# Another order of work in a cross-attention and ternary feed-forward kernel, with the up weights' factor folded away

## The chip, the cores and the metric

The kernel runs on one core of a Trainium2 chip. The metric is the device time of one execution in microseconds, the median over several. "Span" is the time from the first to the last instruction of one profiled execution; some time lies around it.

## What is computed

```python
x = x + mha(layernorm(x), ctx, ctx)          # 16 heads, 4 x 256 queries, 64 keys, causal from the end
n = layernorm(x)
h = silu(bit_linear(n, w_gate)) * bit_linear(n, w_up)      # 256 -> 1024
h = ln_weight * h * rsqrt(mean(h * h) + 1e-6)
x = x + bit_linear(h, w_down)                # 1024 -> 256

def bit_linear(x, w):
    s = 127 / clip(max|x| per row, 1e-5);  qx = clip(round(x * s), -128, 127) / s
    t = 1 / clip(mean|w|, 1e-5);           qw = clip(round(w * t), -1, 1) / t
    return qx @ qw.T
```

The output has 1024 rows of 256 values. The first 192 queries of each batch see only masked keys, so their attention is the mean of the context; the last 64 take a true softmax.

## The kernel before

All operations are written out by hand for each engine, as a queue in program order, and tied by semaphores. An engine does its queue strictly in that order, so the position of a call in its queue is the subject here. The 1024 rows are 8 blocks (`t` = 0 to 7) of 128 rows; two blocks form a group (`g` = 0 to 3). Names that the text uses:

**Prologue.** DMA brings the context, x and the three weight matrices, each in two halves. TensorE does four sets of attention `scores` (small matmuls of 32 rows by 64 columns). VectorE's `soften` masks them and takes the negative maximum, and TensorE's `centre` adds it; ScalarE's `exp` follows. For each weight matrix (GATE, UP, DOWN) ScalarE's `abs_sum` takes the sum of absolute values, TensorE's `mean` adds over partitions, VectorE's `weight_scale` makes mean and reciprocal. `scale_weight` then multiplies a half by the reciprocal and adds a rounding constant (on ScalarE and VectorE for GATE, on ScalarE and GpSimd for UP, on GpSimd twice for DOWN, L367), GpSimd's `round_weight` (L373) takes the constant off, TensorE's `w_fill` (L984) transposes eight blocks, and `weight_t` clips the result to the ternary weights (ScalarE for one half with Sign, L475; VectorE for the other). The rows of x pass through `rows_rstd` and `normalise` (GpSimd, L338 to L353), `quantise_rows` (VectorE, L683), `scale_rows`, `x_fill` (TensorE) and `rows_t`.

**Main stage.** For each block: `project(GATE, t)` and `project(UP, t)` (TensorE, L1033), `silu(t)` (ScalarE, L516), `hidden(t)` (VectorE, L739: up product times a factor times silu), `weigh_h(t)` (GpSimd, L383: times the norm's weight), `square(t)` (ScalarE, L525: the row's sum of squares), `rms(t)` (GpSimd, three small operations from L388), `largest(t)` (VectorE, L747), `denominator`, `invert`, then `scale_h(t)` (ScalarE, L544), `h_fill(t)`, `h_out(t)`, `down(t)` (TensorE, L1060) and `finish(t)`. `row_factors(g)` (ScalarE, L508) makes the factors of gate and up for a group. The attention's weighted values (`p_fill`, `p_out`, `weigh`, `attend`) run in between. TensorE has a single pair of PSUM banks for each of gate and up, so a projection waits for the silu or hidden of the block before.

**Ring.** Transposes and means go through two PSUM banks in turn, in the order of the list `FILLS`; a fill waits until the reader of the fill two before it is done. `warm(n)` is n matmuls of zeros, 128x512 (L899). `project(..., idle=n)` puts n of them ahead.

The wait of the down weights' fill for both rounded halves is L978:

```python
pe.wait_ge(wt_ready, 2 * m + 2 - (k if m < DOWN else 0))
```

Of the kernel before, what the change touches and what calls it, by code (L numbers as in the profile page):

```python
# [5 lines left out]
ALU = mybir.AluOpType  # L6
# [7 lines left out]
P = 128  # L14
# [12 lines left out]
def xattn_bitnet_ffn(nc: bass.Bass, x: bass.AP, ctx_kv: bass.AP, w_gate: bass.AP, w_up: bass.AP,  # L27
# [27 lines left out]
    FILLS = ["kT", "qT", "mean0", "mean1", "w01", "w00", "xA", "w11", "w10", "mean2", "p0", "xB", "p1", "p2",  # L55
# [4 lines left out]
    with ExitStack() as stack:  # L60
# [48 lines left out]
        cgu = sb("cgu", [P, 2, T])  # L109
# [75 lines left out]
        cgu_ready = sem("cgu_ready")  # L185
# [102 lines left out]
        def _(pool):  # L288
# [95 lines left out]

            def rms(t):

                pool.wait_ge(sq_ready, t + 1)
                pool.tensor_scalar(msq[:, t:t + 1], sumsq[:, t:t + 1], 1.0 / I, RMS_EPS,  # L388
                                   ALU.mult, ALU.add).then_inc(rms_step, 1)
                pool.wait_ge(rms_step, t + 1)  # L390
                pool.tensor_tensor(den2[:, t, 1:2], msq[:, t:t + 1], half[:, 0:1], ALU.pow).then_inc(rms_ready, 1)  # L391
                pool.wait_ge(rms_ready, 2 * t + 1)
                pool.tensor_scalar(floor_h[:, t:t + 1], den2[:, t, 1:2], QUANT_EPS / QMAX, 0.0,
                                   ALU.mult, ALU.add).then_inc(rms_ready, 1)
# [12 lines left out]
            round_weight(GATE, 0, wra_ready, 1)  # L407
            scale_weight(UP, 1)
            round_weight(UP, 1, wrp_ready, 1)
            round_weight(UP, 0, wra_ready, 2)  # L410
            scale_rows(0)
            scale_rows(1)
            scale_weight(DOWN, 1)
            scale_weight(DOWN, 0)
            weigh_h(0)
            rms(0)
            round_weight(DOWN, 1, wrp_ready, 2)
            weigh_h(1)
# [20 lines left out]
        def _(act):  # L439
# [62 lines left out]
            def row_factors(g):  # L502

                a, n = GROUPS[g]
                act.wait_ge(wsc_ready, 4)
                act.wait_ge(sx_ready, g + 1)
                for m in (GATE, UP):
                    act.activation(cgu[:, m, a:a + n], inv_s[:, a:a + n], ACT.Copy,  # L508
                                   scale=wmean[:, m:m + 1]).then_inc(cgu_ready, 1)

            def silu(k):
                act.wait_ge(g_ps, k + 1)
                act.wait_ge(cgu_ready, 2 * group_of(k) + 2)
                if k >= 2:
                    act.wait_ge(us_ready, k - 1)
                act.activation(sg[:, k % 2, :], gate_ps[:, :], ACT.Silu,  # L516
                               scale=cgu[:, 0, k:k + 1]).then_inc(silu_ready, 1)
# [42 lines left out]
            abs_sum(UP, 1)  # L560
            exp(0)
            scale_weight(UP)
# [3 lines left out]
            abs_sum(DOWN, 0)  # L566
            weight_t(UP)
            abs_sum(DOWN, 1)
            exp(3)
            row_factors(0)  # L570
            load_table(ACT.Silu, 1)
            silu(0)
            silu(1)
            p_out(0)
            square(0)
            square(1)
            row_factors(1)
            silu(2)
# [4 lines left out]
            silu(3)  # L583
            square(2)
            scale_rows(2)
            weight_t(DOWN)
            h_out(0)
            rows_t(2)
            scale_h(1)
            square(3)  # L590
            row_factors(2)
            silu(4)
            h_out(1)
            scale_h(2)
            silu(5)
            scale_rows(3)
            square(4)
            rows_t(3)
            scale_h(3)
            square(5)  # L600
            row_factors(3)
            silu(6)
# [13 lines left out]
        def _(dve):  # L616
# [42 lines left out]
            def weight_scale(m):  # L659
                filled(dve, f"mean{m}")  # L660
                dve.tensor_scalar(wmean[:, m:m + 1], bank(f"mean{m}")[:, 0:1], QUANT_EPS, None,
                                  ALU.max).then_inc(wsc_ready, 1)
                dve.wait_ge(wsc_ready, 2 * m + 1)
                dve.reciprocal(wscale[:, m:m + 1], wmean[:, m:m + 1]).then_inc(wsc_ready, 1)  # L664

# [66 lines left out]
            def hidden(t):  # L732

                dve.wait_ge(u_ps, t + 1)
                dve.wait_ge(silu_ready, t + 1)
                if t >= 3:
                    dve.wait_ge(sq_ready, t - 2)
                    dve.wait_ge(hw_ready, t - 2)
                dve.scalar_tensor_tensor(us[:, t % 3, :], up_ps[:, :], cgu[:, 1, t:t + 1], sg[:, t % 2, :],  # L739
                                         ALU.mult, ALU.mult).then_inc(us_ready, 1)  # L740
# [20 lines left out]
            def down_factor(t):  # L761
                dve.wait_ge(rec_ready, t + 1)
                dve.wait_ge(wsc_ready, 5)
                dve.tensor_scalar(cd[:, t:t + 1], den2[:, t, 0:1], wmean[:, DOWN:DOWN + 1], rec2[:, t, 1:2],  # L764
# [46 lines left out]
            soften(1)  # L811
            weight_scale(UP)
            soften(2)
            quantise_rows(0)
            soften(3)
            weight_t(GATE)
            rows_t(0)
            weight_t(UP)
            quantise_rows(1)
            weight_scale(DOWN)  # L820
            hidden(0)
# [63 lines left out]
        def _(pe):  # L885
# [180 lines left out]
            scores(1)  # L1066
            scores(2)
            scores(3)
            centre(0)
            mean(UP)  # L1070
# [4 lines left out]
            warm(2, y_ready, 2)  # L1075
# [77 lines left out]
```

## Time and profile before

| | us |
|---|---|
| median of 2 runs | 79.49 (79.28 to 79.69) |
| the profiled execution | 80.03 |
| its span | 78.2 |

The granted clock of TensorE was 0.93 of full speed over the span. In the rows further down, the engines are PE (TensorE's matmuls), PEld (its weight loads), DVE (VectorE), ACT (ScalarE) and POOL (GpSimd). L12 is line 12 of the kernel. A row of a timeline has start, duration, engine, line, operation, what is written and read, and the count of instructions that it merges; in square brackets stands the idle time of the engine before it and what ended it. Durations of neighbours on one engine can overlap a little, so that the distance from one start to the next is the price in a full queue.

### The profile page before, as it was taken

What the parts mean: (1) busy time and instruction counts of PE and PEld (TensorE: products, weight loads), DVE (VectorE), ACT (ScalarE), POOL (GpSimd) and SP (SyncE); (2) the same over time, 40 slices, a digit from 0 to 9 for tenths busy, and PEclk for the clock granted to TensorE, in tenths of its full rate; (3) what the DMA queues carried; (4) which work ended last, traced back from release to release, by engine and by line L of the source; (5) the groups of instructions that cost most, each with busy time, mean ns of one, the idle gap of its engine ahead of it and who ended that gap; (6) DMA issues with size and microseconds to landing.
All of it is one profiled execution on the core that took longest, in us unless ns stands there. A gap on an engine that the chain in (4) does not pass through costs nothing. (4 is left out here: it accounts for less than half of the span.)

```text
span 78.2 us, 1461 instructions
## 1 busy us (share of the span) xinstructions
PE 60.5 (77%) x470; PEld 37.0 (47%) x475; DVE 53.7 (69%) x124; ACT 53.3 (68%) x82; POOL 52.9 (68%) x97
## 2 busy tenths in 40 slices
PE   3989327999998898699665964977998898357960
PEld 1325106995653745246233862722835364346910
DVE  1004595981399471649877499879999899997920
ACT  0706068690449999389999179999999999558000
POOL 5874859994099019487999899988998588930000
PEclk9999997555559999999999999999999999999998
DMA  0799999995000000000000000000010110010442
GB/s 0 217 234 316 362 347 338 270 383 212 10 0 0 0 0 0 0 4 0 4 0 13 0 0 0 0 0 0 12 63 17 50 63 4 0 67 0 99 110 69
DMA packets 5415, 6.38 MB, mean 82 GB/s; under 512 B 416, under 2 KB 5024, under 8 KB 5408
## 3 DMA queue, kind: packets, MB, share of 16 engines
q1 hardware_dynamic: 4672, 5.64, 23.5%
q10 hardware_dynamic: 736, 0.66, 3.3%
q8 instruction: 4, 0.07, 0.3%
q14 instruction: 3, 0.02, 0.1%
HBM read 5.24 MB, written 1.05 MB: 80 GB/s over the span
## 5 line engine op out<-in xcount | busy, mean ns | idle before, releaser
L383 POOL TENSOR_TENSOR hw<-us,lnw 128x1024 f32<-128x1024 f32 (+1 forms) x8 | 17.8, 2231 | 2.4 <-DVE us L739 1.3
L1033 PE MATMUL wide<-w_t,n_xt 128*128 128x512 bf16 x63 | 16.3, 380 | 2.3 <-ACT sg L516 1.0
L739 DVE SCALAR_TENSOR_TENSOR us<-wide,cgu,sg 128x1024 f32<-128x1024 f32 x8 | 10.2, 1279 | 3.7 <-ACT sg L516 3.7
L899 PE MATMUL wide<-zeros 128*128 128x512 bf16 x27 | 9.1, 464 | 2.9 <-ACT sg L516 1.4
L1033 PEld LDWEIGHTS wide<-w_t,n_xt 128*128 128x128 bf16 x64 | 5.5, 98 | 10.4 <-ACT sg L516 2.0
L516 ACT ACTIVATE sg<-wide,cgu 128x1024 f32<-128x1024 f32 x8 | 8.9, 1115 | 1.9 <-PE wide L1033 1.6
L747 DVE TENSOR_REDUCE hmax<-hw 128x1 f32<-128x1024 f32 x8 | 9.7, 1211 | 0.6 <-POOL hw L383 0.6
L544 ACT ACTIVATE hr<-hw,rec 128x1024 f32<-128x1024 f32 (+1 forms) x8 | 8.8, 1094 | 1.7 <-DVE rec L759 1.7
L1060 PE MATMUL acc<-w_t,n_ht 128*128 128x256 bf16 x64 | 8.1, 272 | 0.8 <-DVE n_ht L773 0.8
L525 ACT ACTIVATE junk<-us 128x1024 f32<-128x1024 f32 x8 | 8.4, 1057 | 0.0
L462 ACT ACTIVATE junk<-wraw 128x1024 f32<-128x1024 f32 x6 | 6.3, 1053 | 2.9 <-DMA wraw<-in_L_ffn_w_gate_dram 2.6
L1060 PEld LDWEIGHTS acc<-w_t,n_ht 128*128 128x128 bf16 x64 | 6.0, 97 | 2.7 <-issue 1.5
L1043 PE MATMUL ring<-ident,hr 128*128 128x128 f16 x64 | 4.9, 219 | 2.4 <-ACT hr L544 2.4
L373 POOL TENSOR_SCALAR wtern<-wraw 128x1024 bf16<-128x1024 f32 x6 | 6.2, 1043 | 0.2
L899 PEld LDWEIGHTS wide<-zeros 128*128 128x128 bf16 x31 | 3.1, 111 | 6.8 <-issue 2.5
L1043 PEld LDWEIGHTS ring<-ident,hr 128*128 128x128 f16 x64 | 4.1, 98 | 3.4 <-issue 2.9
L367 POOL TENSOR_SCALAR wraw<-wraw,wscale 128x1024 f32<-128x1024 f32 x3 | 3.3, 1117 | 2.8 <-DVE wscale L664 2.8
L353 POOL TENSOR_SCALAR xn<-ys,negmean,rstd 128x256 f32<-128x256 f32 x8 | 4.9, 617 | 0.4
L984 PE MATMUL ring<-identb,wtern 128*128 128x128 bf16 x48 | 3.8, 229 | 1.7 <-POOL wtern L373 1.7
L984 PEld LDWEIGHTS ring<-identb,wtern 128*128 128x128 bf16 x48 | 3.2, 105 | 3.6 <-ACT p_t L484 1.9
L938 PE MATMUL acc<-k_bd,q_t 32*64 32x128 f32 x32 | 3.3, 365 | 2.0 <-ACT q_t L555 2.0
L391 POOL TENSOR_TENSOR den<-msq,half 128x1 f32<-128x1 f32 x8 | 4.3, 544 | 0.7
(96 smaller groups left out, 121.1 us busy)
## 6 DMA issues: line engine op xcount, KB each, us to landing
wraw<-in_L_ffn_w_gate_dram SPq DMA_DIRECT2D x2, 512.0 KB, 7.7
wraw<-in_L_ffn_w_up_dram SPq DMA_DIRECT2D x2, 512.0 KB, 9.9
wraw<-in_L_ffn_w_down_dram SPq DMA_DIRECT2D x2, 512.0 KB, 8.5
xs<-in_x_dram SPq DMA_DIRECT2D x1, 512.0 KB, 6.4
lnw<-in_L_ffn_ln_weight_dram SPq DMA_DIRECT2D x1, 512.0 KB, 9.6
out_dram<-xs SPq DMA_DIRECT2D x4, 128.0 KB, 1.7
xs<-in_x_dram SPq DMA_DIRECT2D x3, 128.0 KB, 7.8
ctxs<-in_ctx_dram ACTq DMA_DIRECT2D x1, 256.0 KB, 3.4
```

The costliest lines, as they stand in the source:

```text
L383: pool.tensor_tensor(hw[:, t % 3, 0:n], us[:, t % 3, 0:n], lnw[:, 0:n], ALU.mult).then_inc(hw_ready, 1)
L462: act.activation(junk[:, k, 0:n], wraw[m][:, n * k:n * (k + 1)], ACT.Abs, accum_out=absum[:, 2 * m + k:2 * m + k + 1]).then_inc(abs_ready, 1)
L516: act.activation(sg[:, k % 2, :], gate_ps[:, :], ACT.Silu, scale=cgu[:, 0, k:k + 1]).then_inc(silu_ready, 1)
L525: act.activation(junk[:, t % 2, :], us[:, t % 3, :], ACT.Square, accum_out=sumsq[:, t:t + 1]).then_inc(sq_ready, 1)
L544: act.activation(hr[:, t % 2, 0:n], hw[:, t % 3, 0:n], ACT.Copy, bias=MAGIC16, scale=rec2[:, t, 0:1]).then_inc(hr_ready, 1)
L739: dve.scalar_tensor_tensor(us[:, t % 3, :], up_ps[:, :], cgu[:, 1, t:t + 1], sg[:, t % 2, :], ALU.mult, ALU.mult).then_inc(us_ready, 1)
L747: dve.tensor_reduce(hmax[:, t:t + 1], hw[:, t % 3, :], AX.X, ALU.max, apply_absolute_value=True).then_inc(hmax_ready, 1)
L899: pe.matmul(y_ps[1], zeros[:, 0:P], zeros[:, :], start=True, stop=True)
L984: last = pe.transpose(dst[:, P * j:P * (j + 1)], wtern[m][:, at:at + P], identb[:, :])
L1033: last = pe.matmul(ps[:, 512 * j:512 * (j + 1)], n_xt[:, t, h, :], w_t[m][:, h, 512 * j:512 * (j + 1)], start=(h == 0), stop=(h == HH - 1))
L1043: last = pe.transpose(dst[:, P * c:P * (c + 1)], low16(hr[:, t % 2, P * c:P * (c + 1)]), ident16[:, :])
L1060: last = pe.matmul(acc_ps[t % 2][:, 0:D], n_ht[:, t % 2, c, :], w_t[DOWN][:, c, :], start=(c == 0), stop=(c == C - 1))
```

## The change

It does four things.

1. *Factors.* The up matrix' mean is no longer put into a factor of `hidden`. `row_factors` makes only the gate's factor; `hidden` multiplies by the row's own scale alone. The RMS norm that follows takes the factor out again: `rms` multiplies the sum of squares by the squared up mean over 1024 and the floor by the up scale, both from the new `up_factors` on GpSimd; the down factor takes down mean times up mean, a new small VectorE operation in `weight_scale(DOWN)`.
2. *Prologue.* On TensorE two zero matmuls stand behind each of scores 1, 2 and 3, `mean(UP)` ahead of the centrings, `project(UP, 0)` and `project(GATE, 1)` ahead of `mean(DOWN)`. On ScalarE the down sums, `scale_weight(UP)`, the exps, the table load for Silu and `weight_t(UP)` change places, and the second down sum stands behind `silu(0)`. On VectorE and GpSimd the quantising and scaling of the first rows come earlier; `weight_scale(DOWN)` stands behind `hidden(0)`, and GpSimd's down scalings behind `rms(0)`.
3. *Main stage.* ScalarE's silus stand ahead of squares and scalings.
4. *Zero matmuls.* Those ahead of `project(GATE, 1)` and `project(GATE, 5)` are gone.

The diff, without the declarations of the new tensors and semaphores:

```diff
-    FILLS = [..., "w11", "w10", "mean2", "p0", "xB", "p1", "p2",
+    FILLS = [..., "w11", "w10", "mean2", "xB", "p0", "p1", "p2",
...
+            def up_factors():
+
+                pool.wait_ge(wsc_ready, 4)
+                pool.tensor_scalar(up_sq[:, :], wmean[:, UP:UP + 1], wmean[:, UP:UP + 1], 1.0 / I,
+                                   ALU.mult, ALU.mult).then_inc(upc_ready, 1)
+                pool.tensor_scalar(up_floor[:, :], wscale[:, UP:UP + 1], QUANT_EPS / QMAX, 0.0,
+                                   ALU.mult, ALU.add).then_inc(upc_ready, 1)
+
             def rms(t):
 
+                pool.wait_ge(upc_ready, 2)
                 pool.wait_ge(sq_ready, t + 1)
-                pool.tensor_scalar(msq[:, t:t + 1], sumsq[:, t:t + 1], 1.0 / I, RMS_EPS,
+                pool.tensor_scalar(msq[:, t:t + 1], sumsq[:, t:t + 1], up_sq[:, 0:1], RMS_EPS,
...
             round_weight(GATE, 0, wra_ready, 1)
+            scale_rows(0)
             scale_weight(UP, 1)
             round_weight(UP, 1, wrp_ready, 1)
             round_weight(UP, 0, wra_ready, 2)
-            scale_rows(0)
             scale_rows(1)
+            up_factors()
+            weigh_h(0)
+            rms(0)
             scale_weight(DOWN, 1)
             scale_weight(DOWN, 0)
-            weigh_h(0)
-            rms(0)
+            weigh_h(1)
             round_weight(DOWN, 1, wrp_ready, 2)
-            weigh_h(1)
             round_weight(DOWN, 0, wrp_ready, 3)
...
-                for m in (GATE, UP):
-                    act.activation(cgu[:, m, a:a + n], inv_s[:, a:a + n], ACT.Copy,
-                                   scale=wmean[:, m:m + 1]).then_inc(cgu_ready, 1)
+                act.activation(cg[:, a:a + n], inv_s[:, a:a + n], ACT.Copy,
+                               scale=wmean[:, GATE:GATE + 1]).then_inc(cg_ready, 1)
...
             abs_sum(UP, 1)
+            abs_sum(DOWN, 0)
+            scale_weight(UP)
             exp(0)
-            scale_weight(UP)
             weight_t(GATE)
             exp(1)
             exp(2)
-            abs_sum(DOWN, 0)
+            exp(3)
+            load_table(ACT.Silu, 1)
             weight_t(UP)
+            row_factors(0)
+            silu(0)
             abs_sum(DOWN, 1)
-            exp(3)
-            row_factors(0)
-            load_table(ACT.Silu, 1)
-            silu(0)
             silu(1)
             p_out(0)
+            row_factors(1)
             square(0)
+            silu(2)
             square(1)
-            row_factors(1)
-            silu(2)
             p_out(1)
             p_out(2)
             scale_h(0)
             p_out(3)
             silu(3)
+            weight_t(DOWN)
+            scale_rows(2)
             square(2)
-            scale_rows(2)
-            weight_t(DOWN)
+            rows_t(2)
+            row_factors(2)
             h_out(0)
-            rows_t(2)
+            silu(4)
             scale_h(1)
             square(3)
-            row_factors(2)
-            silu(4)
+            silu(5)
             h_out(1)
             scale_h(2)
-            silu(5)
             scale_rows(3)
+            row_factors(3)
+            rows_t(3)
             square(4)
-            rows_t(3)
+            silu(6)
             scale_h(3)
             square(5)
-            row_factors(3)
-            silu(6)
             scale_h(4)
             silu(7)
...
+                if m == DOWN:
+                    dve.tensor_scalar(up_down[:, 0:1], wmean[:, DOWN:DOWN + 1], wmean[:, UP:UP + 1], None,
+                                      ALU.mult).then_inc(updown_ready, 1)
...
             soften(1)
+            quantise_rows(0)
             weight_scale(UP)
             soften(2)
-            quantise_rows(0)
             soften(3)
             weight_t(GATE)
             rows_t(0)
+            quantise_rows(1)
             weight_t(UP)
-            quantise_rows(1)
+            hidden(0)
             weight_scale(DOWN)
-            hidden(0)
             rows_t(1)
...
             scores(1)
+            warm(2, y_ready, 2)
             scores(2)
+            warm(2, y_ready, 2)
             scores(3)
+            warm(2, y_ready, 2)
+            mean(UP)
             centre(0)
-            mean(UP)
             centre(1)
             w_fill(GATE, 1)
             w_fill(GATE, 0)
             centre(2)
-            warm(2, y_ready, 2)
+            centre(3)
             x_fill(0)
             w_fill(UP, 1)
             w_fill(UP, 0)
-            centre(3)
             project(GATE, 0)
+            project(UP, 0)
+            project(GATE, 1)
             mean(DOWN)
-            project(UP, 0)
+            x_fill(1)
             p_fill(0)
-            x_fill(1)
-            project(GATE, 1, idle=2)
             project(UP, 1)
...
             down(0)
+            project(UP, 4)
+            project(GATE, 5)
             h_fill(1)
-            project(UP, 4)
-            project(GATE, 5, idle=2)
             project(UP, 5)
```

## Rows read from the trace of the kernel before

**Rows 1.** The page's first part: busy us, share of the span, instructions.
```profile
PE 60.5 (77%) x470; PEld 37.0 (47%) x475; DVE 53.7 (69%) x124; ACT 53.3 (68%) x82; POOL 52.9 (68%) x97
```

**Rows 2.** Busy time by stretch: stretch, length, engines, granted clock, DMA share, GB/s.
```profile
12.80:13.00 0.20, 0.20 (x7) 0.20 (x4) 0.00 (x0) 0.20 (x2) 0.20 (x1) 0.68 1.11 348
...
23.00:23.20 0.20, 0.20 (x5) 0.20 (x4) 0.20 (x1) 0.00 (x0) 0.20 (x1) 0.72 0.00 0
...
56.00:60.00 4.00, 3.53 (x29) 2.06 (x29) 3.84 (x7) 4.00 (x9) 3.83 (x4) 1.00 0.10 33
```

**Rows 3.** The timeline of GpSimd.
```profile
29.93 2.21 POOL L367 TENSOR_SCALAR wraw<-wraw,wscale 128x1024 f32<-128x1024 f32 x2
...
33.48 2.37 POOL L383 TENSOR_TENSOR hw<-us,lnw 128x1024 f32<-128x1024 f32 x1 [1.34 <-DVE us L739]
...
36.23 0.19 POOL L388 TENSOR_SCALAR msq<-sumsq 128x1 f32<-128x1 f32 x1 [0.37 <-ACT junk L525]
...
40.74 1.05 POOL L373 TENSOR_SCALAR wtern<-wraw 128x1024 bf16<-128x1024 f32 x1
...
62.90 2.37 POOL L383 TENSOR_TENSOR hw<-us,lnw 128x1024 f32<-128x1024 f32 x1 [1.04 <-issue]
```

**Rows 4.** The timeline of VectorE.
```profile
44.25 0.69 DVE L683 TENSOR_REDUCE amax<-xn 128x2 f32<-128x512 f32 x1 [0.97 <-POOL xn L353]
...
45.62 1.28 DVE L739 SCALAR_TENSOR_TENSOR us<-wide,cgu,sg 128x1024 f32<-128x1024 f32 x1
...
59.55 1.22 DVE L747 TENSOR_REDUCE hmax<-hw 128x1 f32<-128x1024 f32 x1
...
61.47 1.28 DVE L739 SCALAR_TENSOR_TENSOR us<-wide,cgu,sg 128x1024 f32<-128x1024 f32 x1 [0.28 <-ACT sg L516]
```

**Rows 5.** The timeline of TensorE's matmuls.
```profile
1.25 4.02 PE L899 MATMUL wide<-zeros 128*128 128x512 bf16 x9 [1.25 <-DVE zeros L636]
...
12.17 1.33 PE L938 MATMUL acc<-k_bd,q_t 32*64 32x128 f32 x16 [1.98 <-ACT q_t L555]
...
14.37 1.33 PE L938 MATMUL acc<-k_bd,q_t 32*64 32x128 f32 x10
...
18.11 2.08 PE L947 MATMUL acc<-negmax,ident 128*128 128x512 f32 x2
19.98 0.85 PE L965 MATMUL ring<-absum,fillN 128*128 128x1 f32 x4
...
27.00 1.08 PE L947 MATMUL wide<-negmax,ident 128*128 128x512 f32 x2
27.92 1.03 PE L1033 MATMUL wide<-w_t,n_xt 128*128 128x512 bf16 x4
...
41.94 0.61 PE L984 MATMUL ring<-identb,wtern 128*128 128x128 bf16 x8 [1.66 <-POOL wtern L373]
42.39 1.03 PE L1033 MATMUL wide<-w_t,n_xt 128*128 128x512 bf16 x4
```

**Rows 6.** The timeline of ScalarE.
```profile
28.47 0.59 ACT L479 ACTIVATE probs<-wide 128x512 f32<-128x512 f32 x1
28.94 0.48 ACT L508 ACTIVATE cgu<-inv_s,wmean 128x2 f32<-128x2 f32 x2
29.44 1.28 ACT L446 ACT_TABLE_LOAD   x1
...
30.84 1.10 ACT L516 ACTIVATE sg<-wide,cgu 128x1024 f32<-128x1024 f32 x1
33.50 1.11 ACT L516 ACTIVATE sg<-wide,cgu 128x1024 f32<-128x1024 f32 x1 [1.56 <-PE wide L1033]
...
34.99 1.06 ACT L525 ACTIVATE junk<-us 128x1024 f32<-128x1024 f32 x1
...
45.42 0.91 ACT L492 ACTIVATE xn<-xn,s_x 128x256 f32<-128x256 f32 x2 [2.13 <-DVE s_x L688]
46.23 1.00 ACT L475 ACTIVATE w_t<-ring 128x1024 bf16<-128x1024 bf16 x1
```

More of the change, by code:

```diff
@@ L52, in xattn_bitnet_ffn @@
     GATE, UP, DOWN = range(3)
-    FILLS = ["kT", "qT", "mean0", "mean1", "w01", "w00", "xA", "w11", "w10", "mean2", "p0", "xB", "p1", "p2",
+    FILLS = ["kT", "qT", "mean0", "mean1", "w01", "w00", "xA", "w11", "w10", "mean2", "xB", "p0", "p1", "p2",
              "p3", "w20", "w21", "h0", "xC", "h1", "h2", "xD"]
@@ L108, in xattn_bitnet_ffn @@
         s_x = sb("s_x", [P, T])
-        cgu = sb("cgu", [P, 2, T])
+        cg = sb("cg", [P, T])
+        up_sq = sb("up_sq", [P, 1])
+        up_floor = sb("up_floor", [P, 1])
+        up_down = sb("up_down", [P, 1])
         n_xt = sb("n_xt", [P, T, HH, P], BF16)
@@ L184, in xattn_bitnet_ffn @@
         sx_ready = sem("sx_ready")
-        cgu_ready = sem("cgu_ready")
+        cg_ready = sem("cg_ready")
+        upc_ready = sem("upc_ready")
+        updown_ready = sem("updown_ready")
         nxtd_ready = sem("nxtd_ready")
@@ L392, in rms @@
                 pool.wait_ge(rms_ready, 2 * t + 1)
-                pool.tensor_scalar(floor_h[:, t:t + 1], den2[:, t, 1:2], QUANT_EPS / QMAX, 0.0,
+                pool.tensor_scalar(floor_h[:, t:t + 1], den2[:, t, 1:2], up_floor[:, 0:1], 0.0,
                                    ALU.mult, ALU.add).then_inc(rms_ready, 1)
@@ L504, in row_factors @@
                 a, n = GROUPS[g]
-                act.wait_ge(wsc_ready, 4)
+                act.wait_ge(wsc_ready, 1)
                 act.wait_ge(sx_ready, g + 1)
-                for m in (GATE, UP):
-                    act.activation(cgu[:, m, a:a + n], inv_s[:, a:a + n], ACT.Copy,
-                                   scale=wmean[:, m:m + 1]).then_inc(cgu_ready, 1)
+                act.activation(cg[:, a:a + n], inv_s[:, a:a + n], ACT.Copy,
+                               scale=wmean[:, GATE:GATE + 1]).then_inc(cg_ready, 1)
             def silu(k):
                 act.wait_ge(g_ps, k + 1)
-                act.wait_ge(cgu_ready, 2 * group_of(k) + 2)
+                act.wait_ge(cg_ready, group_of(k) + 1)
                 if k >= 2:
@@ L516, in silu @@
                 act.activation(sg[:, k % 2, :], gate_ps[:, :], ACT.Silu,
-                               scale=cgu[:, 0, k:k + 1]).then_inc(silu_ready, 1)
+                               scale=cg[:, k:k + 1]).then_inc(silu_ready, 1)
             def square(t):
@@ L738, in hidden @@
                     dve.wait_ge(hw_ready, t - 2)
-                dve.scalar_tensor_tensor(us[:, t % 3, :], up_ps[:, :], cgu[:, 1, t:t + 1], sg[:, t % 2, :],
+                dve.scalar_tensor_tensor(us[:, t % 3, :], up_ps[:, :], inv_s[:, t:t + 1], sg[:, t % 2, :],
                                          ALU.mult, ALU.mult).then_inc(us_ready, 1)
@@ L762, in down_factor @@
                 dve.wait_ge(rec_ready, t + 1)
-                dve.wait_ge(wsc_ready, 5)
-                dve.tensor_scalar(cd[:, t:t + 1], den2[:, t, 0:1], wmean[:, DOWN:DOWN + 1], rec2[:, t, 1:2],
+                dve.wait_ge(updown_ready, 1)
+                dve.tensor_scalar(cd[:, t:t + 1], den2[:, t, 0:1], up_down[:, 0:1], rec2[:, t, 1:2],
                                   ALU.mult, ALU.mult).then_inc(cd_ready, 1)
```

## The prediction

> **What bounds the kernel now.** I read the page first, for the shares of the engines [rows 1]: TensorE's matmuls are busy 77% of the span, VectorE 69%, ScalarE and GpSimd 68% each. No engine is full over the whole span, so I cut the span into stretches [rows 2]. From 56 to 60 us VectorE works 3.84 of 4.00 us, ScalarE 4.00 and GpSimd 3.83: in the main stage three engines are full together, and what has to be found is which of them hands the delay on. The chain of waits gives little here, since it names only the end of the run. So I followed the timelines of single engines.
>
> GpSimd is the one that is late at the two places that count [rows 3]. Its queue runs with no gap but 0.37 us from the weighing of block 0 at 33.48 to the end of the normalisations of group 2. VectorE's row maximum of that group starts right then, at 44.25, after 0.97 us of idling for just that [rows 4], and `hidden(3)`, at 45.62, stands behind it. The same again later: `largest(5)` starts at 59.55, when GpSimd's weighing of block 5 is done, and `hidden(6)` at 61.47 stands behind `largest(5)`. GpSimd then idles 1.04 us at 62.90 [rows 3], but this is no spare time that a late GpSimd could use up: it waits there for `hidden(6)`, which waited for GpSimd. From 33 us on the loop is weighing on GpSimd, maximum and next `hidden` on VectorE, weighing.
>
> In front of the main stage stands another chain: TensorE (scores, mean, centring, transposes), then ScalarE's exps, table load and `silu(0)` at 30.84. TensorE's clock was granted at the lower level, 1.2 GHz, from 12.9 to 23.1 us [rows 2], after TensorE had stood idle for 1.98 us before the first scores [rows 5] and then run small score matmuls. Hence the prices in that stretch: a centring step starts 1.87 us before what follows it at the lower level (18.11 to 19.98) and 0.92 at the upper one (27.00 to 27.92) [rows 5].
>
> **The change, part by part.** *Six zero matmuls among the scores.* At the lower level one costs 4.02 / 9 = 0.45 us with its end [rows 5], about 0.43 in a row, so 6 x 0.43 = 2.6 us on TensorE. Scores 1 to 3 took 18.11 - 14.37 = 3.74 us, so they and the zeros end at 20.7. The mean of the up weights now stands ahead of `centre(0)` and starts at 20.7 instead of 19.98: the up scale is 0.7 us later. `centre(0)` starts at 20.7 + 0.7 = 21.4 instead of 18.11, and most of it is at the lower level: it ends at 23.2. Then, at the upper level, come `centre(1)` 0.92, two weight fills 0.9 (8 transposes are 42.39 - 41.94 = 0.45) and two centrings. With 0.1 more for each centring's wait this gives 27.2 for the last. The two other readings of the clock are priced below.
>
> *ScalarE's prologue.* Both down sums and one factor leave the way to `silu(0)`: one sum goes into the idle time before the up scale, the other behind `silu(0)`. What is left after the last centring is `exp(3)` 0.5, table load and its small operation 30.84 - 29.44 = 1.40, the up weights' sign 0.92 (as from 46.23 to the operation behind it, less than its own 1.00) and one factor of 0.25 (two took 29.44 - 28.94 = 0.50) [rows 6]: 27.2 + 3.1 = 30.3, and 30.4 with the waits. `silu(0)` is 0.45 us earlier, no more, because the zeros take back most of what the sums give. The work that hid the zeros would have been TensorE's waiting for the up mean; they are longer than it by the 0.7 above.
>
> *GpSimd's order.* Silu start to weighing start is 33.48 - 30.84 = 2.64, so `weigh_h(0)` starts at 33.05. The two down scalings (2.21 us for both) ran at 29.93 to 32.1, wholly inside GpSimd's wait for `hidden(0)` [rows 3]. They now stand behind `rms(0)`, since the down sum itself runs only after `silu(0)` and its mean only after `project(GATE, 1)`. There nothing covers them. `rms(0)` waits for `square(0)` on ScalarE: `silu(0)` ends at 31.5, `project(GATE, 1)` takes 1.03 (its two zeros are gone), `silu(1)` ends at 33.7, `p_out(0)` waits for a fill behind the down mean until 34.0 and takes 0.5, then a factor of 0.25, then 1.06 for the square [rows 6]: 35.9, so `rms(0)` starts at 36.0 instead of 36.23. From there all of GpSimd's queue is the old one plus the scalings: -0.2 + 2.2 = +2.0. The weights' rounding ends at 43.8 instead of 41.8 (40.74 + 1.05), the normalisations at 46.2, and `hidden(3)` moves from 45.62 to 47.6. At `hidden(6)` the wait of 0.28 for `silu(6)` goes, as that silu now stands ahead of a square and a scaling [rows 4]: -0.3. Total +1.7 us.
>
> *TensorE's gap.* Behind the rounding of the down weights stand their fill, and behind that `project(UP, 3)`, `h_fill(0)` and the attention's matmuls. TensorE waited 1.66 us there, to 41.94 [rows 5]. Now `p_fill(3)` ends near 39.7 and the fill starts at 43.8: a gap of 4.1 us, and the clock had fallen at 12.9 after a gap of about half that. If it falls here, the fill, the projection, the second fill and `h_fill(0)` (0.45 + 0.87 + 0.45 + 0.45 = 2.2) take 2.2 us more at worst; 0.9 of it is covered, because `hidden(3)` stands at 47.6 anyway, so `attend` is 1.3 us late at most. VectorE has some waits for GpSimd behind that, which take up a part. Bounds 0 and +1.3; I take +0.3, as the old gap of 1.66 did no harm and the new one is uncertain in length.
>
> *At nothing.* Four up factors leave ScalarE (0.25 each), which had gaps of 1.56 and 2.13 us in the main stage [rows 6]. That engine is not the late one, so they bring nothing; without that cover they would give at most 1.0. Two small GpSimd operations (`up_factors`, about 0.2 each) fall in the wait for `hidden(0)`; if that wait went they would cost 0.5. One small VectorE operation per run and the changed scalars cost 0 to 0.2, covered by VectorE's waiting for `project(UP, 1)`. The silus in front of squares make `silu(2)`, `silu(4)` and `silu(6)` earlier, and `hidden` doesn't follow, as it waits for GpSimd's products. The zeros taken out ahead of `GATE, 1` are in the sum, those ahead of `GATE, 5` stood in a wait.
>
> Sum: +1.7 + 0.3 = +2.0 us against the profiled execution's 80.03 (span 78.2 and 1.8 around it), which is 0.54 above the median of the runs shown, 79.49. So 79.5 + 2.0 = 81.5.
>
> **The rivals.**
> *The clock comes back early.* The zeros use the whole array, and might bring the upper level back near 19.7 instead of 23.1. The last zeros, the mean and two centrings then take half, and `silu(0)` starts at about 28.7, 1.7 us before my walk: 79.5 + 2.0 - 1.7 = 79.8, no change. For: before the rise the array was full for some time. Against: `centre(0)` from 18.11 on, a full array as well, brought no rise by 20. The same result comes if VectorE or ScalarE take up 1.5 us of GpSimd's lateness anywhere. Chance 0.25.
>
> *The clock comes back late.* `centre(0)` starts 3.3 us later than before, and the rise could follow it, to 26 us or so. Three centrings and the fills then run at the lower level: half of 3.4 us, some 1.4 us with what ScalarE hides. 82.9. Chance 0.13.
>
> *ScalarE sets the pace (the other side).* If the main stage waits for silus more than for weighing, ScalarE's gaps of 1.56 and 2.13 and three factors (0.75) go and one sum (1.04) comes in: -3.4 us, 76.1. It decides if GpSimd, in spite of its 2.2 us more, has its products ready before `silu(3)` and `silu(5)`. For: ScalarE is full from 56 to 60. Against: the waits at 44.25 and 59.55 are for GpSimd. Chance 0.08.
>
> *Table loads.* The down sum uses Abs, and now runs after the load for Silu. In this trace Sign runs after that load with no further one, at 46.23 [rows 6]; Abs never does. If it needs one, then two loads of 1.28 come between `silu(0)` and `silu(1)`: 81.5 + 2.6 = 84.1. The Trainium skill (ScalarE: Activation LUTs, section "Table sets: the hidden batching unit") says that cheap functions, Abs among them, are in every set, by which this costs nothing; the trace agrees for Sign alone. The same page ("What ACT_TABLE_LOAD costs") gives about 2.66 us for a switch with its drain, by which the rival would stand at 86.8; this trace shows 1.40 from a load's start to the next operation's. Chance 0.04.
>
> **How the numbers follow.** My own case has 0.50 and a range of its own of 80.6 to 82.4 (the gap's term from 0 to 1.3, the prologue 0.5 either way). Faster by over 2% (below 77.9; about what a measurement of this kernel can tell from no change) is the ScalarE case, 0.08. Slower by over 2% (above 81.1) is the part of mine above that, 0.37, the late clock 0.13 and the loads 0.04: 0.54. The rest, 0.13 of mine and 0.25, is 0.38. The range 79.3 to 83.0 leaves out the ScalarE case, the loads and a little of either end.
>
> **What would show it.** Right: the clock low from 12.9 to about 23; `silu(0)` at 30.2 to 30.7; GpSimd's two down scalings after `rms(0)`, with no gap around them; the weights' rounding ending near 43.8; a TensorE gap of some 4 us ahead of the down fill; VectorE's maximum of group 2 at about 46.2 with a wait for GpSimd before it. Wrong: `silu(0)` before 29.5, a maximum of group 2 before 45, or a wait of `hidden` for a silu after that; a third table load. If GpSimd's lateness at `hidden(3)` is there and the end is not late, then the step from `hidden(3)` to the end has failed, not the prologue.

## The result and the profile after

| | us |
|---|---|
| changed kernel, median of 11 runs | 86.87 (84.13 to 88.67) |
| kernel before, median of 10 runs beside it | 79.47 (79.17 to 81.25) |
| ratio to before, 95% interval | 1.063 (1.056 to 1.070) |
| the profiled execution, and its span | 83.57, 81.8 |

The change makes the kernel 6% slower by the ratio and 9% by the medians; the forecast was 2.5%, and the time lies outside the range. The ratio compares the shortest executions of each kernel with each other, and most executions of the changed kernel are longer than those: a second set (below) gave 86.92 and a ratio of 1.112 (1.098 to 1.125).

GpSimd's timeline of the changed kernel, beside [rows 3]:

```profile
33.78 2.37 POOL L388 TENSOR_TENSOR hw<-us,lnw 128x1024 f32<-128x1024 f32 x1 [2.71 <-DVE us L756]
...
36.92 0.27 POOL L402 TENSOR_SCALAR msq<-sumsq,up_sq 128x1 f32<-128x1 f32 x1 [0.78 <-ACT junk L539]
...
38.28 2.21 POOL L372 TENSOR_SCALAR wraw<-wraw,wscale 128x1024 f32<-128x1024 f32 x2
...
42.78 2.06 POOL L378 TENSOR_SCALAR wtern<-wraw 128x1024 bf16<-128x1024 f32 x2
...
65.50 0.27 POOL L402 TENSOR_SCALAR msq<-sumsq,up_sq 128x1 f32<-128x1 f32 x1 [1.13 <-ACT junk L539]
```

The two down scalings (38.28) stand bare between `rms(0)` and the next weighing, as read ahead. GpSimd runs from 36.92 to the rounding's end at 44.84 without a gap, 1.0 us later than the 43.8 that I had named. New is the last row: `rms(5)` waits 1.13 us for ScalarE.

VectorE, beside [rows 4]:

```profile
22.33 0.16 DVE L675 TENSOR_SCALAR wmean<-ring 128x1 f32<-128x1 f32 x1 [4.36 <-PE ring L982]
...
47.28 0.69 DVE L700 TENSOR_REDUCE amax<-xn 128x2 f32<-128x512 f32 x1 [0.56 <-POOL xn L358]
...
48.81 1.28 DVE L756 SCALAR_TENSOR_TENSOR us<-wide,inv_s,sg 128x1024 f32<-128x1024 f32 x1
...
64.83 1.28 DVE L756 SCALAR_TENSOR_TENSOR us<-wide,inv_s,sg 128x1024 f32<-128x1024 f32 x1
66.79 0.21 DVE L771 TENSOR_SCALAR den<-hmax,floor_h 128x1 f32<-128x1 f32 x1 [0.68 <-POOL floor_h L407]
...
67.91 1.27 DVE L756 SCALAR_TENSOR_TENSOR us<-wide,inv_s,sg 128x1024 f32<-128x1024 f32 x1
...
78.55 0.48 DVE L800 SCALAR_TENSOR_TENSOR xs<-acc,cd,ys 128x256 f32<-128x256 f32 x1 [0.24 <-PE acc L1077]
```

The maximum of group 2 is 3.0 us later than before, and `hidden(3)` 3.2 (48.81 for 45.62). From `hidden(6)` to `hidden(7)` it is 3.1 us instead of 2.4 (63.89 less 61.47 in the kernel before), with a wait of 0.68 for GpSimd between them. The first row shows a wait of 4.36 us for the up mean.

TensorE, beside [rows 5]:

```profile
13.43 1.52 PE L955 MATMUL acc<-k_bd,q_t 32*64 32x128 f32 x16
...
15.84 1.97 PE L955 MATMUL wide<-k_bd,q_t 32*64 32x128 f32 x16
17.75 1.03 PE L916 MATMUL wide<-zeros 128*128 128x512 bf16 x2
18.71 1.97 PE L955 MATMUL wide<-k_bd,q_t 32*64 32x128 f32 x16
20.61 1.03 PE L916 MATMUL wide<-zeros 128*128 128x512 bf16 x2
21.44 0.85 PE L982 MATMUL ring<-absum,fillN 128*128 128x1 f32 x4
22.15 2.97 PE L964 MATMUL acc<-negmax,ident 128*128 128x512 f32 x4
...
44.98 1.01 PE L1001 MATMUL ring<-identb,wtern 128*128 128x128 bf16 x8 [3.85 <-POOL wtern L378]
```

Scores 1 to 3 and the zeros take from 13.43 to 21.44. One set of scores alone takes 1.9 us (15.84 to 17.75), a pair of zeros 0.8 to 1.0. Ahead of the down fill is the gap of 3.85 us, and in it the granted clock falls to 1.2 GHz, from 44.7 to 48.1 us. It falls once more in this execution, from 71.9 to 75.3. And ScalarE, beside [rows 6]:

```profile
31.12 1.11 ACT L530 ACTIVATE sg<-wide,cg 128x1024 f32<-128x1024 f32 x1
32.13 1.05 ACT L477 ACTIVATE junk<-wraw 128x1024 f32<-128x1024 f32 x1
```

`silu(0)` is 0.3 us later than before, not 0.45 earlier. The down sum (32.13, Abs) follows it without a table load. So this profile splits its 4.05 us at the last `finish` (78.55 for 74.50 in the kernel before) into 0.3 before `silu(0)` and 3.8 behind it.

### The profile page after: what moved, and what is told of

The parts are those of the page before. It is cut to its first block, busy times and chain, and to the rows that moved or that the text cites. A ratio compares the mean times of both kernels' runs of the same rounds, so it can differ in the third digit from the quotient of the medians.

```text
span 81.8 us, 1469 instructions
## 1 busy us (share of the span) xinstructions
PE 66.1 (81%) x469; PEld 39.5 (48%) x475; DVE 53.8 (66%) x125; ACT 52.9 (65%) x78; POOL 54.3 (66%) x99
## 4 chain that ended last, share of the span: by engine, by line
POOL 16%; PE 12%; issue 10%; DVE 8%; ACT 7%; DVEq 0%; POOLq 0%; ACTq 0%
DVE us L756 5%; PE acc L1077 5%; POOL hw L388 4%; ACT hr L558 3%; POOL wraw L372 3%; POOL wtern L378 2%; PE wide L1050 2%; PE ring L1060 2%; ACT junk L539 2%; PE wide L916 2%; POOL den L405 2%; DVE hmax L764 1%; ACT sg L530 1%; POOL xn L358 1%; POOL msq L402 1%
## 5 line engine op out<-in xcount | busy, mean ns | idle before, releaser
L756 DVE SCALAR_TENSOR_TENSOR us<-wide,inv_s,sg 128x1024 f32<-128x1024 f32 x8 | 10.2, 1278 | 3.2 <-ACT sg L530 2.2
L916 PE MATMUL wide<-zeros 128*128 128x512 bf16 x27 | 10.2, 508 | 1.7 <-DVE zeros L650 1.3
L530 ACT ACTIVATE sg<-wide,cg 128x1024 f32<-128x1024 f32 x8 | 8.9, 1113 | 1.3 <-PE wide L1050 1.0
L1077 PE MATMUL acc<-w_t,n_ht 128*128 128x256 bf16 x64 | 9.1, 292 | 0.8 <-DVE n_ht L790 0.6
L490 ACT ACTIVATE w_t<-ring 128x1024 bf16<-128x1024 bf16 x3 | 3.0, 1017 | 5.8 <-PE ring L1001 5.8
L483 ACT ACTIVATE wraw<-wraw,wscale 128x1024 f32<-128x1024 f32 x2 | 2.3, 1148 | 5.5 <-DVE wscale L678 5.5
```

The costliest lines, as they stand in the source:

```text
L530: act.activation(sg[:, k % 2, :], gate_ps[:, :], ACT.Silu, scale=cg[:, k:k + 1]).then_inc(silu_ready, 1)
L756: dve.scalar_tensor_tensor(us[:, t % 3, :], up_ps[:, :], inv_s[:, t:t + 1], sg[:, t % 2, :], ALU.mult, ALU.mult).then_inc(us_ready, 1)
L916: pe.matmul(y_ps[1], zeros[:, 0:P], zeros[:, :], start=True, stop=True)
L1077: last = pe.matmul(acc_ps[t % 2][:, 0:D], n_ht[:, t % 2, c, :], w_t[DOWN][:, c, :], start=(c == 0), stop=(c == C - 1))
```

## The experiments

The first three columns below are read from each kernel's own profile: the start of `silu(0)`, the stretch from it to the start of the last `finish` on VectorE (43.66 us in the kernel before, 47.43 in the changed one), and the time at which the clock is back at 2.4 GHz. A profile is a single execution. The stretch was the same to 0.1 us in two profiles of the changed kernel, while `silu(0)` moves with the clock from one execution to the next. Within the stretch the clock stayed at 2.4 GHz in the kernel before, with ScalarE's new order, with the factor folded and in the first run of the new prologue; it also stayed up with the gap filled. In the other profiles it fell for 3 to 10 us in all. The medians come from several rounds, in which that of the kernel before was 79.5 to 80.3.

| kernel | `silu(0)` | stretch | upper clock back at | median of the run |
|---|---|---|---|---|
| before | 30.84 | 43.66 | 23.1 | 79.5 |
| changed | 31.12 | 47.43 | 24.2 | 86.87 |
| before, down scalings late | 30.61 | 45.87 | 22.8 | 82.96 |
| before, ScalarE's new order | 31.60 | 45.71 | 25.0 | 82.25 |
| before, factor folded | 29.84 | 43.94 | 22.5 | 79.86 |
| before, six zeros | 34.97 | 44.33 | 25.8 | 83.38 |
| changed, again | 34.11 | 47.50 | 28.4 | 86.92 |
| changed, twelve zeros | 35.39 | 47.50 | 29.6 | 87.95 |
| changed, no zeros | 27.30 | 47.77 | 20.8 | 82.24 |
| changed, down weights early | 32.64 | 46.93 | 27.2 | 84.79 |
| changed, gap filled | 32.45 | 47.24 | 26.8 | 85.63 |
| changed, main stage of before | 34.33 | 46.44 | 28.6 | 84.54 |
| changed, no zeros, down early | 28.45 | 46.29 | 21.9 | 80.32 |
| the same, square 5 first | 30.01 | 44.43 | 25.1 | 80.02 |
| before, new prologue, no zeros, down early | 30.15 | 43.59 | 25.1 | 77.98 |
| the same again | 28.77 | 44.22 | 22.5 | 78.71 |
| the same, factor folded | 28.63 | 44.01 | 23.5 | 78.22 |

**The down scalings alone, in the kernel before.**

```diff
             scale_rows(1)
-            scale_weight(DOWN, 1)
-            scale_weight(DOWN, 0)
             weigh_h(0)
             rms(0)
+            scale_weight(DOWN, 1)
+            scale_weight(DOWN, 0)
+            weigh_h(1)
             round_weight(DOWN, 1, wrp_ready, 2)
-            weigh_h(1)
```

> The kernel before, with one edit: GpSimd's two down scalings stand behind rms(0) instead of in its wait for hidden(0); everything else as before. If GpSimd's queue carries the lateness through the main stage, the normalisation of group 2 ends about 2 us later (46.3 instead of 44.2 us), hidden(3) starts at 47.5 to 48, and the run is 1.6 to 2.8 us longer than before (81.1 to 82.3). If ScalarE or VectorE sets the pace of the main stage, the 2.2 us vanish in GpSimd's slack: less than 0.5 us.

GpSimd and then VectorE of this kernel:

```profile
33.25 2.38 POOL L383 TENSOR_TENSOR hw<-us,lnw 128x1024 f32<-128x1024 f32 x1 [3.52 <-DVE us L739]
...
37.20 2.22 POOL L367 TENSOR_SCALAR wraw<-wraw,wscale 128x1024 f32<-128x1024 f32 x2
39.38 2.36 POOL L383 TENSOR_TENSOR hw<-us,lnw 128x1024 f32<-128x1024 f32 x1
41.72 2.06 POOL L373 TENSOR_SCALAR wtern<-wraw 128x1024 bf16<-128x1024 f32 x2
```

```profile
46.23 0.69 DVE L683 TENSOR_REDUCE amax<-xn 128x2 f32<-128x512 f32 x1 [0.57 <-POOL xn L353]
...
47.60 1.28 DVE L739 SCALAR_TENSOR_TENSOR us<-wide,cgu,sg 128x1024 f32<-128x1024 f32 x1
```

82.96 us, a ratio of 1.037 (1.000 to 1.073), by the median a little above what I expected. The stretch grew by 2.21 us, and the two scalings take 2.22: all of it passes through GpSimd's queue to the end, though they were only moved past one wait. GpSimd's idle time before `weigh_h(0)` is now 3.52 and was 1.34. The edit also puts `weigh_h(1)` ahead of the first rounding, as in the changed kernel; that leaves the length of GpSimd's queue as it is. TensorE waited 3.87 us ahead of the down fill in this run, and the clock fell from 43.4 to 46.7 us, with nothing left over in the stretch for it.

**ScalarE's order alone, in the kernel before** (lines from `p_out(0)` to `square(5)` as in the diff of the change, no other edit).

> The kernel before with ScalarE's main-stage order of the changed kernel (silus ahead of squares and scalings) and nothing else. If GpSimd paces the stage, earlier silus bring nothing, and square(5) behind silu(6) makes rms(5) late, which VectorE's denominator(5) ahead of hidden(7) waits for: 0.4 to 1.2 us longer. If ScalarE paces it: 1 us or more shorter.

GpSimd and VectorE of it, around blocks 5 to 7:

```profile
64.65 0.19 POOL L388 TENSOR_SCALAR msq<-sumsq 128x1 f32<-128x1 f32 x1 [2.18 <-ACT junk L525]
```

```profile
63.12 1.28 DVE L739 SCALAR_TENSOR_TENSOR us<-wide,cgu,sg 128x1024 f32<-128x1024 f32 x1
65.77 0.21 DVE L754 TENSOR_SCALAR den<-hmax,floor_h 128x1 f32<-128x1 f32 x1 [1.37 <-POOL floor_h L393]
...
66.89 1.27 DVE L739 SCALAR_TENSOR_TENSOR us<-wide,cgu,sg 128x1024 f32<-128x1024 f32 x1
```

82.25 us, a ratio of 1.035 (1.013 to 1.057); the stretch is 2.05 longer. `rms(5)` waits 2.18 us for `square(5)`, which stands behind `silu(6)` now; `denominator(5)` waits 1.37 us for `rms(5)`; and `hidden(7)` stands behind `denominator(5)` in VectorE's queue: 3.77 us from `hidden(6)` to `hidden(7)` for 2.42. That is 1.35 of the 2.05; another 0.36 is there by `rms(0)` (5.75 us behind `silu(0)` for 5.39), as `square(0)` has the two factors of `row_factors(1)` ahead of it. A further 0.53 comes between `hidden(3)` and `hidden(6)`, and 0.19 comes off behind `hidden(7)`; I did not follow these two to one operation. The mechanism was expected, its size was under-stated.

**The factor folded, in the kernel before** (every order kept, `up_factors()` behind `scale_rows(1)`).

> The kernel before with the up factor folded into the norm, every order kept. Two of the three operations of each rms take a value per row in place of a constant and took 0.07 us more each in the changed kernel: about 0.15 per rms on GpSimd, 0.8 us over the five or six that stand on the path; ScalarE is relieved by 0.25 us per group, which shows only if it paces the stage. So 0.3 to 1.0 us longer by GpSimd's queue, up to 1 us shorter by ScalarE's.

The operation that makes the mean square, in this kernel's groups on GpSimd (busy, mean ns, idle before):

```profile
L402 POOL TENSOR_SCALAR msq<-sumsq,up_sq 128x1 f32<-128x1 f32 x8 | 2.1, 266 | 1.1 <-ACT junk L539 0.5
```

It took 231 ns on average in the kernel before: 0.19 us for seven of the eight blocks, 0.51 for the last. The stretch grew 0.28 us, while the whole run shows no difference: 79.86 us, ratio 0.985 (0.969 to 1.002). The fold is neither a cost nor a gain that can be measured in the run.

**The six zeros, in the kernel before.**

```diff
             scores(1)
+            warm(2, y_ready, 2)
             scores(2)
+            warm(2, y_ready, 2)
             scores(3)
+            warm(2, y_ready, 2)
```

> The kernel before with the six zero matmuls among the scores and nothing else. If the zeros push the centrings back and with them the return of TensorE's clock, silu(0) starts 1 to 3.5 us later than 30.8 and the run is as much longer (80.5 to 83). If they are covered by ScalarE's own work before silu(0), or bring the clock back sooner, the run stays within 0.5 us of before.

TensorE of it:

```profile
13.94 1.97 PE L938 MATMUL acc<-k_bd,q_t 32*64 32x128 f32 x16
15.84 1.03 PE L899 MATMUL wide<-zeros 128*128 128x512 bf16 x2
16.80 1.97 PE L938 MATMUL wide<-k_bd,q_t 32*64 32x128 f32 x16
18.71 1.03 PE L899 MATMUL wide<-zeros 128*128 128x512 bf16 x2
19.67 1.97 PE L938 MATMUL wide<-k_bd,q_t 32*64 32x128 f32 x16
21.57 1.03 PE L899 MATMUL wide<-zeros 128*128 128x512 bf16 x2
22.40 1.92 PE L947 MATMUL acc<-negmax,ident 128*128 128x512 f32 x2
```

83.38 us, a ratio of 1.053 (1.039 to 1.068), more than my whole forecast from this one edit, and more than the 80.5 to 83 expected here. The rows are those of an execution of 84.93 us; there `silu(0)` came 4.1 us later than in the kernel before. The clock also fell from 53.2 to 56.5 us, and the stretch is 0.67 us longer. From the first of these rows to the first centring it is 8.46 us, where the kernel before took 3.74 for the same scores (14.37 to 18.11) [rows 5]: 4.72 more. The six zeros explain 2.75 of it (0.96, 0.96 and 0.83 for the pairs). The other 1.97 is the scores themselves: each set takes 1.90 us between zeros, 5.71 for three, for 3.74. In the kernel before, the matmuls of one set start between those of the next, as its TensorE timeline shows:

```profile
15.29 0.48 PE L938 MATMUL wide<-k_bd,q_t 32*64 32x128 f32 x2
15.49 0.42 PE L938 MATMUL acc<-k_bd,q_t 32*64 32x128 f32 x2
15.56 0.42 PE L938 MATMUL wide<-k_bd,q_t 32*64 32x128 f32 x2
15.71 0.42 PE L938 MATMUL acc<-k_bd,q_t 32*64 32x128 f32 x2
```

"acc" is set 1, "wide" sets 2 and 3. The sets use different 32 rows of the array, and their matmuls overlap where nothing that uses the whole array stands between them. That it is the overlap which is lost, and not a cost of the zeros' own, agrees with set 0, which always stands alone: at the lower clock, with no zeros near, it took 1.90 us too (11.95 to 13.85, in the changed kernel's second profile below). The Trainium skill (TensorEngine Tiling (Array Packing), section "Overview") has the array's smaller tiles as independent ones; the 3.74 us against 5.71 agree with that.

**The changed kernel again, and with twelve zeros.** The second has `warm(4, y_ready, 2)` in place of each `warm(2, ...)`.

> The changed kernel once more, with a profile of its own. Its executions lie at 83.6 to 88.7 us while the stretch from silu(0) to the last finish was 47.4 us in the one profiled. If the rest of that spread lies in the prologue, in how late TensorE's clock comes back, a profile of a longer execution shows the return at 26 us or later and silu(0) at 32.5 to 35, with the stretch behind it still 47 to 48. If it lies in the tail, silu(0) stays near 31 and the stretch is longer.

> The changed kernel with four zeros behind each of scores 1 to 3 instead of two. If zeros only take TensorE's time at the lower level, the six more cost up to 2.6 us: silu(0) at 33.5 to 37 and the run at 87 to 90. If, being dense enough now, they bring the clock back while the scores still run (before 20 us), everything behind them runs at the upper level and silu(0) starts at 29 to 31: 82 to 85.

The stretch of the changed kernel's second profile in which the clock rises (the column behind the engines is the granted clock, 0.50 below and 1.00 above, and 0.75 where it changes in the middle), then its TensorE and ScalarE:

```profile
28.20:28.60 0.40, 0.40 (x8) 0.40 (x7) 0.00 (x0) 0.01 (x1) 0.00 (x0) 0.75 0.00 0
```

```profile
11.95 1.97 PE L955 MATMUL acc<-k_bd,q_t 32*64 32x128 f32 x16 [1.42 <-ACT q_t L569]
13.85 1.01 PE L982 MATMUL ring<-absum,fillN 128*128 128x1 f32 x4
14.79 1.97 PE L955 MATMUL acc<-k_bd,q_t 32*64 32x128 f32 x16
...
17.65 1.97 PE L955 MATMUL wide<-k_bd,q_t 32*64 32x128 f32 x16
19.56 1.03 PE L916 MATMUL wide<-zeros 128*128 128x512 bf16 x2
20.52 1.97 PE L955 MATMUL wide<-k_bd,q_t 32*64 32x128 f32 x16
...
23.25 0.85 PE L982 MATMUL ring<-absum,fillN 128*128 128x1 f32 x4
23.96 3.76 PE L964 MATMUL acc<-negmax,ident 128*128 128x512 f32 x4
```

```profile
34.11 1.11 ACT L530 ACTIVATE sg<-wide,cg 128x1024 f32<-128x1024 f32 x1
```

This execution took 86.94 us. Its stretch is 47.50, the same as in the first to 0.07; `silu(0)` is 3.0 us later. So the usual time of the changed kernel is 3.3 us lost in the prologue (34.11 for 30.84) and 3.8 behind it, and the first profile happened to catch an early return of the clock. Twelve zeros gave 87.95 us, 1.0 more than the 86.92 of this set, with the clock back at 29.6: denser zeros bring it back no sooner. In every profile in the table the upper level came back 2 to 7 us after the first centring began, so a late first centring goes with a late clock. It does not set the time alone: with the first centring at 18.11 in both, the clock was back at 23.1 us in the kernel before and at 25.0 with ScalarE's new order. What decides within those 2 to 7 us stays open.

**The zeros taken out of the changed kernel.**

> The changed kernel without the six zero matmuls among the scores, nothing else. If they only delay the up mean and centre(0), the up scale is ready some 2 us earlier (20.5 instead of 22.7), silu(0) starts 0.7 to 1.5 us earlier, and the run is as much shorter. If they help the clock to come back, it comes back later without them and silu(0) is no earlier: no gain, or a loss of up to 1 us.

82.24 us, a ratio of 1.042 (1.030 to 1.054). `silu(0)` starts at 27.30, 3.5 us ahead of the kernel before and 3.8 ahead of the changed kernel's first profile, where I expected 0.7 to 1.5: the zeros cost more than their own length, and here the clock was back at 20.8. In this execution the prologue's new order is a gain once the zeros are gone. The stretch is 47.77, so the main stage's loss is not the prologue's.

**Down weights early, and the gap filled, in the changed kernel.** The first puts `abs_sum(DOWN, 1)` beside `abs_sum(DOWN, 0)`, `mean(DOWN)` ahead of `project(UP, 0)`, `weight_scale(DOWN)` ahead of `hidden(0)` and the scalings ahead of `weigh_h(0)`. The second:

```diff
             p_fill(3)
+            pe.wait_ge(us_ready, 3)
+            for _ in range(12):
+                pe.matmul(up_ps[:, 0:512], zeros[:, 0:P], zeros[:, :], start=True, stop=True)
             w_fill(DOWN, 0)
```

> The changed kernel with the down weights prepared early again: the second down sum beside the first in ScalarE's idle time before the up scale, the down mean ahead of project(UP, 0), its scale ahead of hidden(0), GpSimd's two scalings ahead of weigh_h(0), where they lie in its wait. If the uncovered scalings are the main cost, GpSimd's queue is 2.2 us shorter from rms(0) on, TensorE's gap before the down fill shrinks from 3.9 to under 2 us, the clock doesn't fall at 44.7, and the run is 2.5 to 4 us shorter than the changed kernel (80.5 to 82). If the silus' new places or the prologue are the main cost, it gains less than 1.5 us.

> The changed kernel with twelve zero matmuls into the up bank, behind hidden(2) and ahead of the down weights' fill, in the 3.9 us in which TensorE stands idle. If the gap is why the clock falls at 44.7 us, it stays at the upper level there; project(UP, 3), the second down fill and h_fill(0) take half, scale_rows(2) and attend come about 1 us earlier, and the run is 0.4 to 1.3 us shorter. If the fall costs nothing, as VectorE waits for GpSimd anyway, the run stays the same within 0.3 us.

The first gave 84.79 us, 2.1 below the changed kernel's median, with a ratio of 1.070 (1.055 to 1.085) between the 1.063 and 1.112 of the changed kernel's two sets, and well above the 80.5 to 82 that I expected. Its profile says why. From `silu(0)` to `hidden(3)` it is 15.11 us instead of 17.69, and to `hidden(7)` 34.37 instead of 36.79, so the 2.4 us are there. The tail lost most of it: from `hidden(7)` to the last `finish` 12.56 us instead of 10.64, at the lower clock:

```profile
72.00:78.00 6.00, 5.19 (x33) 3.65 (x32) 4.26 (x12) 2.76 (x3) 0.35 (x2) 0.50 0.16 46
```

And the clock was back in the prologue only at 27.2. Why it fell in this tail is open. It fell at 44.3 in this kernel as well, so my expectation that the smaller gap, 2.17 us, keeps it up was wrong.

The second kept the clock at the upper level from 26.8 us on; in the changed kernel it had fallen from 44.7 to 48.1:

```profile
44.00:48.00 4.00, 3.59 (x28) 1.92 (x27) 1.91 (x2) 0.76 (x1) 3.73 (x7) 1.00 0.00 0
```

The stretch is 47.24 for 47.43, `hidden(3)` 17.71 us behind `silu(0)` for 17.69. So the gap did make the clock fall here, and the fall cost 0.2 to 0.3 us at most, since VectorE waited for GpSimd. The length of the gap does not settle it in other kernels: ahead of the down fill TensorE waited 2.51 us with ScalarE's new order and the clock stayed up, and 2.17 with the down weights early and it fell. The run gave 85.63 us, 1.2 below the changed kernel's median; only the 0.2 of the stretch can be the filled gap's, and the rest is the prologue, which the edit doesn't touch, with the clock back at 26.8.

**Combinations.**

> The changed kernel with the main stage's orders of before: ScalarE's from p_out(0) to silu(6), and TensorE's h_fill(1) ahead of project(UP, 4) with the two zeros ahead of project(GATE, 5). ScalarE's order alone, in the kernel before, made silu(0) to the last finish 2.05 us longer (45.7 instead of 43.7). If that holds in the changed kernel, this stretch falls from 47.4 to 45 to 46 and the run from some 84.5 to 82.5 to 83.5. If the late down scalings hide it, under 0.7 us comes off.

> The changed kernel without the six zeros among the scores and with the down weights prepared early (both down sums in ScalarE's idle time before the up scale, down mean ahead of project(UP, 0), down scale ahead of hidden(0), GpSimd's two scalings ahead of weigh_h(0)). Without the zeros alone silu(0) started at 27.3, GpSimd then idled 2.7 us for hidden(0), and its two scalings (2.2 us) stood bare behind rms(0). If both terms are as read, silu(0) stays near 27.3 and from there to hidden(7) it is about 34.8 us instead of 37: some 2.2 us less than without the zeros alone, 78.5 to 80.3 in all. If another wait takes the place of the scalings, as in the run with the down weights early and the zeros in, less than 1 us comes off.

> The kernel without zeros and with early down weights, with one more edit: scale_h(3) and square(5) stand ahead of silu(6) again. Without the edit rms(5) on GpSimd waited 2.0 us for square(5), and hidden(7) stood 3.97 us behind hidden(6), instead of 2.42 in the kernel before. If that one place is most of what ScalarE's order costs, the distance falls to 2.4 to 3.0 and silu(0) to the last finish from 46.3 to 45.0. If silu(6), now later, takes its place, hidden(6) is later by as much and nothing comes off.

The changed kernel with the main stage's orders of before: 84.54 us, stretch 46.44: 1.0 off, less than the 1.4 to 2.4 that I expected. Only 0.1 to 0.2 of it is there by `hidden(6)`, the rest comes behind it. I take it that the late down scalings cover what the order costs ahead of `hidden(6)`; no run separates this from TensorE's order, which the edit changes too. Without zeros and with the down weights early: 80.32 us, a ratio of 1.011 (0.989 to 1.033), stretch 46.29. There the scalings lay in GpSimd's wait but for 0.3 us, and `rms(5)` waited 2.0 us for `square(5)`:

```profile
61.76 0.26 POOL L402 TENSOR_SCALAR msq<-sumsq,up_sq 128x1 f32<-128x1 f32 x1 [2.02 <-ACT junk L539]
```

With `scale_h(3)` and `square(5)` ahead of `silu(6)` again, VectorE shows:

```profile
61.62 1.28 DVE L756 SCALAR_TENSOR_TENSOR us<-wide,inv_s,sg 128x1024 f32<-128x1024 f32 x1 [0.34 <-ACT sg L530]
...
64.04 1.28 DVE L756 SCALAR_TENSOR_TENSOR us<-wide,inv_s,sg 128x1024 f32<-128x1024 f32 x1
```

2.42 us between the two instead of 3.97, and a stretch of 44.43, 1.9 less from this one place; `silu(6)` took little of it back. The medians are 80.02 and 80.32; in the profiled execution of the one with the shorter stretch the clock came back later, at 25.1 for 21.9.

**The prologue that is left, in the kernel before** (no zeros, both down sums in ScalarE's idle time, main stage of before; with and without the fold).

> The kernel before with the changed prologue alone, without its six zeros, and with the down weights early: both down sums in ScalarE's idle time, exps ahead of table load, up mean ahead of the centrings; factors and main stage as before. In two other kernels this prologue brought silu(0) to 27.3 and 28.5 instead of 30.8. If the stretch from silu(0) to the last finish stays at the 43.7 of before, the run is 2 to 3 us shorter than before (76.5 to 78). If the down scalings, which then wait for a later down mean, or the taken-out zeros cost on TensorE, 0 to 1 us.

> The same with the up factor folded into the norm. In the kernel before, the fold made the stretch from silu(0) to the last finish 0.3 us longer in one profile, while the whole run was 0.2 to 0.8 us shorter in its rounds. If GpSimd's longer rms is what counts: 0.2 to 0.5 us slower than the kernel without the fold; if ScalarE's relief: as much faster.

> The kernel before with the changed prologue without zeros and with early down weights, once more with five rounds for an interval: 77.0 to 78.5 us, a ratio to before of 0.97 to 0.985, if the clock returns at the same times as in the first four executions.

77.98 us in four runs and 78.71 in twelve, beside 79.6 and 79.87 for the kernel before, but the ratio is 1.004 (0.998 to 1.010), not the 0.97 to 0.985 expected. With the fold 78.22, ratio 0.994 (0.985 to 1.003). `silu(0)` starts at 28.6 to 30.2 with a stretch of 43.6 to 44.2. The medians are lower by 1.2 to 1.6 us, yet in the larger set the shortest executions are level, 77.88 and 77.89. The intervals don't show a gain; no version was shown to beat the kernel before.

## Why the prediction was wrong, point by point

- *GpSimd's queue carries the lateness, and the down scalings cost 2.2 us.* Right, shown by the edit alone: 2.21. `hidden(3)` waits for the maximum of group 2, and that for GpSimd, as drawn.
- *"6 x 0.43 = 2.6 us on TensorE", with the up mean at 20.7.* This term was mis-sized. The zeros are 2.75, but they also end the overlap of three sets of scores, 2.0 us more: 4.7 in all. Rows 5 held the hint: 1.25 us per set in a row, at the lower clock, was no more than the 1.26 of set 0 (12.17 to the mean at 13.43) with the upper clock for half its time.
- *`silu(0)` at 30.4.* It was 31.12 and 34.11 in two profiles. The first was the milder by luck: scores 1 started 0.9 us earlier in it than in the kernel before, which hid part of the missing 2.0. The rival that I gave 0.13, the clock coming back late, is the usual case, if the second profile stands for the longer executions: 9 of the 12 of the first set and all 4 of the second are above 85 us. I had it priced at 1.4 us; with the missing 2.0 that makes 33.8, near the 34.11.
- *The zeros could bring the clock back early (0.25).* Wrong: neither six nor twelve did.
- *Silus ahead of squares, and "`hidden` doesn't follow".* This step failed: a term that I put at nothing. I followed the silus to `hidden` and not the squares to `rms`, `denominator` and the `hidden` queued behind it. Alone it costs 2.05 us. In the changed kernel the delays add up at first and then fall together in part. By `hidden(3)` they are 2.21 for the scalings, 0.36 for the order and 0.32 for the fold, 2.89 in all, and 2.91 were measured. Over the whole stretch 2.21 + 2.05 + 0.28 is 4.54, against 3.77 to 3.84 measured.
- *The slack of 0.3 at `hidden(6)`.* Nothing came off there: counted from `silu(0)`, `hidden(3)` came 2.9 us later, `hidden(6)` 3.1 (33.71 for 30.63) and `hidden(7)` 3.7.
- *TensorE's gap and the clock, +0.3.* The gap (3.85 us for my 4.1) and the fall were there; the price was 0.2 to 0.3 at most.
- *Factors at nothing.* 0.28 in the stretch, nothing that can be measured in the run.
- *Table loads.* None came: Abs at 32.13 follows `silu(0)` at once, as the Trainium skill's rule on cheap functions (ScalarE: Activation LUTs, "Table sets: the hidden batching unit") says.
- *ScalarE sets the pace.* Refuted by the same run that showed its order to matter: its squares were late for GpSimd, while earlier silus brought `hidden` nothing.

## What to carry to other kernels

An operation that fills an engine's wait is free only there: moved behind the wait, the two scalings cost their whole length, 2.2 us, to the end of the run. When an engine's order is changed, follow both what comes earlier and what it pushes back: the reader of the pushed-back result may be a tiny operation with the critical one queued behind it. Work of the whole array between small matmuls on separate rows costs more than its own length, and work that keeps the array warm is paid for if it stands ahead of what the path waits for.

## What was not expected of the hardware

- Sets of 32-row matmuls on different rows of the array overlap: 3.74 us for three sets at the lower clock, 5.7 for the sets alone with full-array zeros between them.
- The upper clock came back at 20.8 to 29.6 us over these kernels, 24.2 and 28.4 in two executions of the same one, worth 3.0 us at `silu(0)`.
- A GpSimd operation of one value per row took 0.26 to 0.27 us with a value per row in place of a constant, 0.19 before.
